# Routing gates spread inside SBUF, and a residual added by the DMA path, in a convolution block with four experts

## The chip, the cores and the metric

The kernel runs on the 8 cores of one Trainium2 chip; each core takes 4 of the 32 images and none talks to another. The metric is the device time in microseconds of the slowest core, and a kernel's time is the median of its runs. The engines of a core are named as in the profile: PE (matrix multiply; PEld its weight loads), DVE (vector), ACT (activations), POOL (GpSimd) and SP, which here only issues DMAs.

## The reference

Every pixel is a token with 256 channels (inputs 32 x 256 x 80 x 80, float32). Cut to what matters:

```python
x_in   = silu(bn1(einsum('bchw,oc->bohw', x, w1)))        # 256 -> 128 channels
tokens = x_in as (N, 128)
logits = tokens @ router_w.T + router_b                   # 4 experts
topw, topi = top_k(softmax(logits), 2); topw /= topw.sum()
wd     = zeros(N, 4) with topw put at topi                # two gates of four are not zero
ye     = silu(ebn(einsum('nc,eoc->neo', tokens, ew[:, :, :, 1, 1])))
moe    = einsum('neo,ne->no', ye, wd)                     # the four experts' sum, by gates
out    = silu(bn3(einsum('bchw,oc->bohw', moe, w3))) + x  # 128 -> 256 channels, residual
```

## The kernel before

A core's 25,600 tokens are cut into 50 chunks of 512 (`CHUNK`). Channels lie on the 128 partitions, tokens along the free axis. One chunk goes through these steps; n is its number, and the steps of the router run once for a pair of chunks.

- `load` (SP): 512 KB of x into one of 16 places of `x_ring`. The place is free when the residual of chunk n-16 has been added.
- `conv` (PE, L702), `token_silu` and `high_tokens` (ACT), `low_tokens` (DVE, L616): the tokens, kept as a high and a low part for the matmuls.
- `router` (PE), `turn_logits` (DVE), then small steps between POOL, DVE and ACT: `part_sums`, `whole_logits`, `differences`, `ties` (POOL), `who_beats` (DVE, L577), `ranks`, `flips`, `halves` (DVE), `signs`, `signed_logits` (POOL), `gaps` (DVE), `gap_tanh` (ACT), `turn_sign`, `weights` (POOL, L427), and `turn_gates` (DVE, L611), which leaves the pair's gates in `weight_T`, 128 partitions of 32 values.
- The gates must then stand on all 128 partitions, as `gates` (four chunk slots of 2 halves x 4 experts x 256 tokens on each partition). `gates_to_rows` (SP, L321) writes `weight_T` to `gates_dram` in DRAM, 16 KB; `gates_to_all` (SP) waits for that and reads it back twice for each chunk: experts 2 and 3 into partitions 0, 32, 64 and 96 (L329, 16 KB), experts 0 and 1 broadcast into all partitions (L332, 512 KB). `spread_rows` (DVE, L638) copies the rows of experts 2 and 3 from the first partition of each block of 32 to the other 31, with a stream shuffle in place. `SPREAD = 2` is the number of experts treated that way.
- `expert0` to `expert3` (PE, L687, L688 and L690) into the four banks of `ps_y`, and `expert_silu0` to `expert_silu3` (ACT, L496).
- `mul01` (DVE, L622, into `acc`): experts 0 and 1 by their gates, when `gates_in` says that the broadcast has landed. `mul23` (DVE, L622, back into `ps_y`): experts 2 and 3. `add_pairs` (DVE, L649) adds the two into `acc`; `last_add` (POOL, L436) adds the two halves of `acc` into `mix`.
- `output0` and `output1` (PE, L746) and `output_silu0` and `output_silu1` (ACT, L505), into one of five places of `out_ring`.
- `residual` (POOL, L441): `out_ring` plus `x_ring`, one 128 x 1024 instruction. `store` (SP, L345) sends the chunk out. For the last two chunks (`LATE_SUMS`) DVE adds the residual instead (L663).

`expert0` and `expert1` of chunk n overwrite what `mul01` of chunk n-1 reads, so PE waits for it (`low_products`); `expert2` waits for `sums_made`, the semaphore of `add_pairs`. The last eight chunks or so have no `conv` beside them, since it runs about eight chunks ahead.

Each engine works through a list written out beforehand. `program_order` sorts the steps by n minus a lead in chunks; the leads stand in one table for each engine:

```python
DVE_ORDER = {..., "turn_gates": 1.1972, "spread_rows": -0.5, "mul01": -0.5656, "mul23": -0.6386, "add_pairs": -1.0647}
POOL_ORDER = {..., "weights": -0.0596, "last_add": -2.5, "residual": -5.4882}
SP_ORDER = {"load": 13.7136, "gates_to_rows": 2.8502, "gates_to_all": 2.6221, "store": -3.1718}
```

A step with lead 1.2 stands in the list 1.2 chunks ahead of its chunk's number, one with -0.5 half a chunk behind it. An engine goes on to the next step of its list when the one ahead of it has been issued, so a step that waits holds up all behind it.

## Time and profile before

| | |
|---|---|
| median of 3 runs | 386.35 us (386.05 to 389.86) |
| the profiled execution | 390.16 us |
| its span on the slowest core (4) | 388.6 us (cores: 371.1 to 388.6) |
| PE busy | 357.2 us, 92% |
| DVE busy | 318.9 us, 82% |
| ACT busy | 263.5 us, 68% |
| POOL busy | 238.4 us, 61% |
| HBM read, written | 53.79 MB, 26.62 MB |

The span runs from the first to the last instruction of a core. Matmuls are pipelined and their ends are modelled, so a busy PE is not PE at its peak. An L number is a line of the kernel before. DMA times run from issue to landing.

### The profile page before, as it was taken

Reading aid. Unit: us, or ns where it says so; the run is one execution under the profiler, and the core shown is the slowest. Engines: PE = TensorE matmul, PEld = TensorE weight load, DVE = VectorE, ACT = ScalarE, POOL = GpSimd, SP = SyncE. Lnnn points to the kernel's source line nnn. Section 1 sums busy time; section 2 is a strip of 40 time slices with the busy share of each in tenths; the row PEclk is TensorE's granted clock in tenths of the full one; section 3 lists DMA queues with packets and bytes.
Section 4 is the critical chain, followed back from the end, with each engine's and each line's share of the span. In section 5 each row is a group of like instructions: output and inputs, shape, how many; then the busy total and the mean of one; then the engine's idle time right before and its main releaser. Section 6 shows DMA issues by size and latency. Waiting matters only on the chain.

```text
span 388.6 us, 5989 instructions; the slowest of 8 cores (371.1 to 388.6 us)
## 1 busy us (share of the span) xinstructions
PE 357.2 (92%) x1231; PEld 217.6 (56%) x1231; DVE 318.9 (82%) x496; ACT 263.5 (68%) x431; POOL 238.4 (61%) x310
## 2 busy tenths in 40 slices
PE   5999999999999999999899999989799999877792
PEld 4456566666656556566456665555366655444460
DVE  3258799999898789898689889878679899997783
ACT  1467677787877677777477868767477777666651
POOL 4333357678576575676566757747466677766743
PEclk9899999999999999999899999999899999999987
DMA  7974747799998977989788888998896667668854
GB/s 192 314 255 116 197 133 214 210 262 199 224 270 194 232 247 188 256 215 222 234 209 235 229 215 247 215 196 178 236 214 198 193 166 177 132 195 164 191 191 162
DMA packets 46587, 80.80 MB, mean 208 GB/s; under 512 B 6472, under 2 KB 8648, under 8 KB 46552
## 3 DMA queue, kind: packets, MB, share of 16 engines
q1 hardware_dynamic: 46264, 79.90, 78.1%
q10 hardware_dynamic: 288, 0.52, 0.5%
q14 instruction: 24, 0.20, 0.2%
q8 instruction: 11, 0.18, 0.2%
HBM read 53.79 MB, written 26.62 MB: 207 GB/s over the span
## 4 chain that ended last, share of the span: by engine, by line
PE 39%; DMA 35%; DVE 10%; issue 8%; ACT 4%; SPq 2%; DVEq 1%; POOL 0%; ACTq 0%; POOLq 0%
DMA gates<-gates_dram 22%; DMA gates_dram<-weight_T 11%; PE ps_tok L702 9%; PE ps_y L687 6%; PE ps_out L746 6%; PE ps_y L690 5%; PE ps_y L688 5%; PE ps_mix L746 4%; DVE ps_y L622 4%; DVE acc L622 3%; ACT ps_y L496 2%; DMA x_ring<-x 2%; PE ps_logits L718 2%; PE ps_logits L720 2%; SPq L329 1%
## 5 line engine op out<-in xcount | busy, mean ns | idle before, releaser
L496 ACT ACTIVATE ps_y<-ps_y,shift 128x512 f32<-128x512 f32 x200 | 132.1, 662 | 32.0 <-PE ps_y L690 28.3
L436 POOL TENSOR_TENSOR mix<-acc 128x512 f32<-128x512 f32 x50 | 64.9, 1297 | 104.1 <-DVE acc L649 104.1
L687 PE MATMUL ps_y<-tok_hi,wT_hi 128*128 128x512 f32 x200 | 105.9, 529 | 18.7 <-DVE acc L622 15.0
L441 POOL TENSOR_TENSOR out_ring<-out_ring,x_ring 128x1024 f32<-128x1024 f32 x48 | 114.1, 2376 | 0.1
L622 DVE TENSOR_TENSOR acc<-ps_y,gates 128x1024 f32<-128x1024 f32 x50 | 61.0, 1220 | 37.0 <-DMA gates<-gates_dram 36.9
L702 PE MATMUL ps_tok<-x_ring,w1T 128*128 128x512 f32 x176 | 84.5, 603 | 1.6 <-DMA x_ring<-x 1.0
L690 PE MATMUL ps_y<-tok_lo,wT_hi 128*128 128x512 f32 x200 | 79.7, 398 | 0.0
L688 PE MATMUL ps_y<-tok_hi,wT_lo 128*128 128x512 f32 x200 | 79.4, 397 | 0.0
L687 PEld LDWEIGHTS ps_y<-tok_hi,wT_hi 128*128 128x128 f32 x200 | 38.4, 192 | 67.8 <-issue 65.2
L638 DVE STREAM_SHUFFLE gates<-gates 128x1024 f32<-128x1024 f32 x50 | 67.3, 1347 | 0.0
L622 DVE TENSOR_TENSOR ps_y<-ps_y,gates 128x1024 f32<-128x1024 f32 x50 | 61.3, 1227 | 6.1 <-ACT ps_y L496 5.8
L649 DVE TENSOR_TENSOR acc<-ps_y,acc 128x1024 f32<-128x1024 f32 x50 | 60.6, 1212 | 0.5 <-issue 0.2
L481 ACT ACTIVATE ps_tok<-ps_tok,shift 128x512 f32<-128x512 f32 x44 | 29.1, 662 | 45.5 <-PE ps_tok L702 45.5
L702 PEld LDWEIGHTS ps_tok<-x_ring,w1T 128*128 128x128 f32 x176 | 33.4, 191 | 43.3 <-issue 41.5
L746 PE MATMUL ps_out<-mix,w3T 128*128 128x512 f32 x100 | 53.4, 617 | 1.1 <-POOL mix L436 1.1
L746 PE MATMUL ps_mix<-mix,w3T 128*128 128x512 f32 x100 | 51.2, 592 | 0.1
L688 PEld LDWEIGHTS ps_y<-tok_hi,wT_lo 128*128 128x128 f32 x200 | 38.4, 192 | 16.1 <-issue 12.1
L505 ACT ACTIVATE out_ring<-ps_out,shift 128x512 f32<-128x512 f32 x50 | 34.5, 690 | 17.5 <-PE ps_out L746 17.5
L690 PEld LDWEIGHTS ps_y<-tok_lo,wT_hi 128*128 128x128 f32 x200 | 38.0, 190 | 8.8
L505 ACT ACTIVATE out_ring<-ps_mix,shift 128x512 f32<-128x512 f32 x50 | 34.4, 688 | 9.7 <-PE ps_mix L746 9.5
L616 DVE TENSOR_TENSOR tok_lo<-ps_tok,tok_hi 128x512 fp32r<-128x512 f32 x44 | 29.8, 677 | 8.0 <-ACT tok_hi L487 8.0
L718 PE MATMUL ps_logits<-tok_hi,router_both 128*128 128x256 f32 x100 | 27.5, 297 | 0.6 <-DVE tok_lo L616 0.6
(75 smaller groups left out, 311.4 us busy)
## 6 DMA issues: line engine op xcount, KB each, us to landing
gates<-gates_dram SPq DMA_DIRECT2D x50, 512.0 KB, 8.1
x_ring<-x SPq DMA_DIRECT2D x48, 512.0 KB, 7.1
out<-out_ring SPq DMA_DIRECT2D x46, 512.0 KB, 5.9
out<-out_ring SPq DMA_DIRECT2D x8, 256.0 KB, 3.2
x_ring<-x SPq DMA_DIRECT2D x4, 256.0 KB, 8.7
gates<-gates_dram SPq DMA_DIRECT2D x50, 16.0 KB
gates_dram<-weight_T SPq DMA_DIRECT2D x25, 16.0 KB, 3.4
late_raw<-w_late ACTq DMA_DIRECT2D x1, 384.0 KB, 6.2
```

The lines of the kernel that those rows point to most:

```text
L436: nc.gpsimd.tensor_tensor(mix[:, n % 2], acc[:, n % 2, 0], acc[:, n % 2, 1], ALU.add)\
L441: nc.gpsimd.tensor_tensor(out_ring[:, :, out_place(n)], out_ring[:, :, out_place(n)], x_ring[:, :, x_place(n)], ALU.add).then_inc(res_adde ...
L496: silu = nc.scalar.activation(ps_y[:, e], ps_y[:, e], ACT.Silu, bias=shift[:, 1 + e:2 + e])
L505: nc.scalar.activation(out_ring[:, j, out_place(n)], output_bank(j)[:, :], ACT.Silu, bias=shift[:, 1 + E + j:2 + E + j]).then_inc(out_silu ...
L622: return nc.vector.tensor_tensor(where.rearrange("p e (h c) -> p e h c", h=2), ps_y[:, e:e + 2].rearrange("p e (h c) -> p e h c", h=2), ga ...
L638: nc.vector.stream_shuffle(rows, rows, [0] * BLOCK).then_inc(rows_spread, 1)
L649: nc.vector.tensor_tensor(acc[:, n % 2], ps_y[:, 2:4], acc[:, n % 2], ALU.add).then_inc(sums_made, 1)
L687: nc.tensor.matmul(where, wT_hi[:, m0 + k], hi[k], start=(k == 0), stop=False)
L688: nc.tensor.matmul(where, wT_lo[:, m0 + k], hi[k], start=False, stop=False)
L690: last = nc.tensor.matmul(where, wT_hi[:, m0 + k], lo[k], start=False, stop=(k == len(hi) - 1))
L702: last = nc.tensor.matmul(token_bank(n)[:, :], w1T[:, k], x_ring[:, k, x_place(n)], start=(k == 0), stop=(k == KC - 1))
L746: nc.tensor.matmul(output_bank(j)[:, :], w3T[:, j], mix[:, n % 2], start=True, stop=True)\
```

## The change

All four experts' gates now go the way that those of experts 2 and 3 went, without DRAM. `gates_to_rows` copies `weight_T` within SBUF into partitions 0, 32, 64 and 96 of `gates`, four DMAs for a pair of chunks, each with both chunks and all experts (16 KB). `gates_to_all` is gone. `spread_rows` runs two shuffles for a chunk, one for each pair of experts, each of the shape of the one before.

`mul23` writes into `acc`, which is twice as large, instead of `ps_y`, and `expert2` of the next chunk waits for `mul23`. `add_pairs` moves from DVE to POOL, in SBUF.

`residual` is no longer a POOL instruction but a DMA that POOL issues: it reads x from `x_ring` and adds it into `out_ring`. `load` and `store` wait for its landing. The memset of `gates` at the start covers all of it. The leads of several steps differ.

```diff
-            "output0": -2.9084, "output1": -3.1104, "conv": 7.8794}
+            "output0": -3.08, "output1": -3.1104, "conv": 7.8794}
-             "output_silu0": -2.0012, "output_silu1": -2.4936}
+             "output_silu0": -2.46, "output_silu1": -2.4936}
-             ... "turn_gates": 1.1972, "spread_rows": -0.5, "mul01": -0.5656,
-             "mul23": -0.6386, "add_pairs": -1.0647}
+             ... "turn_gates": 1.1972, "spread_rows": -0.09, "mul01": -0.5656,
+             "mul23": -0.58}
-              ... "last_add": -2.5, "residual": -5.4882}
+              ... "add_pairs": -2.76, "last_add": -2.92, "residual": -4.47}
-SP_ORDER = {"load": 13.7136, "gates_to_rows": 2.8502, "gates_to_all": 2.6221, "store": -3.1718}
+SP_ORDER = {"load": 13.7136, "gates_to_rows": 2.8502, "store": -3.0}
...
             def load(n):
-                    sp.wait_ge(res_added, n - X_CHUNKS + 1)
+                    before = n - X_CHUNKS
+                    sp.wait_ge(res_added[before % 2], 16 * (before // 2 + 1))
...
             def gates_to_rows(n):
                 sp.wait_ge(gates_turned, pair(n) + 1)
-                sp.dma_start(gates_dram[slot].rearrange("n h e (b c) -> (n h e b) c", c=BLOCK), weight_T[:, slot])\
-                    .then_inc(gates_out, 16)
+                at = n % GATE_SLOTS
+                for head in range(0, P, BLOCK):
+                    sp.dma_start(gates[head:head + 1, at:at + 2].rearrange("p n h e (b c) -> p (n h e b) c", c=BLOCK),
+                                 weight_T[:, pair(n) % PAIR_SLOTS]).then_inc(rows_in[at // 2], 16)
-            def gates_to_all(n):
...
             def store(n):
-                        sp.wait_ge(res_added, n + 1)
+                        sp.wait_ge(res_added[n % 2], 16 * (n // 2 + 1))
...
+            def add_pairs(n):
+                pool.wait_ge(high_products, n + 1)
+                nc.gpsimd.tensor_tensor(acc[:, n % 2, 0:2], acc[:, n % 2, 0:2], acc[:, n % 2, 2:4], ALU.add)\
+                    .then_inc(sums_made, 1)
...
             def residual(n):
+                if n >= 2:
+                    pool.wait_ge(res_added[n % 2], 16 * (n // 2))
                 pool.wait_ge(out_silu[CO - 1], n + 1)
-                nc.gpsimd.tensor_tensor(out_ring[:, :, out_place(n)], out_ring[:, :, out_place(n)],
-                                        x_ring[:, :, x_place(n)], ALU.add).then_inc(res_added, 1)
+                pool.dma_start(out_ring[:, :, out_place(n)], x_ring[:, :, x_place(n)], accum_op=ALU.add)\
+                    .then_inc(res_added[n % 2], 16)
...
-            nc.gpsimd.memset(gates[:, :, :, E - SPREAD:], 0.0)
+            nc.gpsimd.memset(gates[:, :, :, :], 0.0)
...
             def mul01(n):
-                dve.wait_ge(gates_in[n % GATE_SLOTS], 16 * (n // GATE_SLOTS + 1))
+                dve.wait_ge(rows_spread[0], n + 1)
...
             def spread_rows(n):
-                dve.wait_ge(rows_in[n % GATE_SLOTS], 16 * (n // GATE_SLOTS + 1))
-                rows = gates[:, n % GATE_SLOTS, :, E - SPREAD:]
-                nc.vector.stream_shuffle(rows, rows, [0] * BLOCK).then_inc(rows_spread, 1)
+                if n % 2 == 0:
+                    dve.wait_ge(rows_in[n % GATE_SLOTS // 2], 16 * (P // BLOCK) * (n // GATE_SLOTS + 1))
+                for h in range(E // 2):
+                    rows = gates[:, n % GATE_SLOTS, :, 2 * h:2 * h + 2]
+                    nc.vector.stream_shuffle(rows, rows, [0] * BLOCK).then_inc(rows_spread[h], 1)
...
-                products(n, 2, ps_y[:, 2:4]).then_inc(high_products, 1)
+                products(n, 2, acc[:, n % 2, 2:4]).then_inc(high_products, 1)
-            def add_pairs(n):
-                dve.wait_ge(high_products, n + 1)
-                nc.vector.tensor_tensor(acc[:, n % 2], ps_y[:, 2:4], acc[:, n % 2], ALU.add).then_inc(sums_made, 1)
...
                 elif n >= 1 and e == 2:
-                    pe.wait_ge(sums_made, n)
+                    pe.wait_ge(high_products, n)
```

## Rows read from the trace of the kernel before

**Rows 1.** The head of the page: the span, and busy time by engine.

```profile
span 388.6 us, 5989 instructions; the slowest of 8 cores (371.1 to 388.6 us)
PE 357.2 (92%) x1231; PEld 217.6 (56%) x1231; DVE 318.9 (82%) x496; ACT 263.5 (68%) x431; POOL 238.4 (61%) x310
```

**Rows 2.** The chain that ended last, 60 to 96 us: start, length, what.

```profile
81.41 1.72 PE ps_tok L702 x4
...
88.10 1.72 PE ps_tok L702 x4
```

**Rows 3.** Timeline of PE: start, length, engine, line, operation, idle time before.

```profile
30.16 0.79 PE L687 MATMUL ps_y<-tok_hi,wT_hi 128*128 128x512 f32 x1
...
319.14 0.79 PE L687 MATMUL ps_y<-tok_hi,wT_hi 128*128 128x512 f32 x1
...
369.30 0.47 PE L687 MATMUL ps_y<-tok_hi,wT_hi 128*128 128x512 f32 x1 [2.24 <-DVE acc L622]
```

**Rows 4.** Who waited for whom: us in total, times, longest.

```profile
DVE acc L622 <- DMA gates<-gates_dram: 36.9, 25, 3.9
...
PE ps_y L687 <- DVE acc L622: 15.0, 15, 2.7
...
POOL weight L427 <- POOL turned_sign L417: 5.2, 24, 0.6
```

**Rows 5.** The chain that ended last, 145 to 166 us.

```profile
146.83 3.45 DMA gates_dram<-weight_T
...
150.34 0.53 SPq L329
...
150.92 7.46 DMA gates<-gates_dram
...
158.54 1.24 DVE acc L622
```

**Rows 6.** The tile weight_T: duration of the issue in ns, and its landing.

```profile
L321 SPq DMA_DIRECT2D gates_dram<-weight_T x25: 332/332/343, 26.7 to 358.1; - x25
...
DMA to landing us min/median/max: 1.4/3.4/5.5
```

**Rows 7.** Groups by line and shape: count, busy us, mean ns, idle before.

```profile
L441 POOL TENSOR_TENSOR out_ring<-out_ring,x_ring 128x1024 f32<-128x1024 f32 x48 | 114.1, 2376 | 0.1
...
L638 DVE STREAM_SHUFFLE gates<-gates 128x1024 f32<-128x1024 f32 x50 | 67.3, 1347 | 0.0
L436 POOL TENSOR_TENSOR mix<-acc 128x512 f32<-128x512 f32 x50 | 64.9, 1297 | 104.1 <-DVE acc L649 104.1
L622 DVE TENSOR_TENSOR ps_y<-ps_y,gates 128x1024 f32<-128x1024 f32 x50 | 61.3, 1227 | 6.1 <-ACT ps_y L496 5.8
L622 DVE TENSOR_TENSOR acc<-ps_y,gates 128x1024 f32<-128x1024 f32 x50 | 61.0, 1220 | 37.0 <-DMA gates<-gates_dram 36.9
L649 DVE TENSOR_TENSOR acc<-ps_y,acc 128x1024 f32<-128x1024 f32 x50 | 60.6, 1212 | 0.5 <-issue 0.2
...
L577 DVE TENSOR_SCALAR beats<-diff 128x128 f32<-128x128 f32 x25 | 19.4, 776 | 2.3 <-POOL diff L396 2.3
```

**Rows 8.** Two stretches: PE, PEld, DVE, ACT, POOL busy; PEclk, DMA share, GB/s.

```profile
10.00:20.00 10.00, 9.36 (x25) 4.26 (x24) 2.31 (x4) 5.13 (x8) 3.91 (x5) 0.89 0.98 316
60.00:100.00 40.00, 40.00 (x145) 25.28 (x144) 38.81 (x59) 30.88 (x51) 28.42 (x37) 1.00 0.85 219
```

**Rows 9.** The tile beats on DVE: duration in ns, least, median, greatest.

```profile
L577 DVE TENSOR_SCALAR beats<-diff x25: 185/646/1912, 20.3 to 338.4; 128x128 f32<-128x128 f32 x25
```

**Rows 10.** The tensor out: SP's issue of its stores, ns.

```profile
L345 SPq DMA_DIRECT2D out<-out_ring x54: 372/418/1222, 63.8 to 385.3; - x54
```

**Rows 11.** Waits of SP's own queue.

```profile
SPq L318 <- DVE weight_T L611: 155.2, 25, 8.8
```

**Rows 12.** DMA issues: size each, median us to landing.

```profile
x_ring<-x SPq DMA_DIRECT2D x48, 512.0 KB, 7.1
out<-out_ring SPq DMA_DIRECT2D x46, 512.0 KB, 5.9
```

More of the change, by code:

```diff
@@ L46 @@
 GATE_SLOTS = 4
-SPREAD = 2
 PAIR_SLOTS = 2
@@ L66 @@
 PE_ORDER = {"router": 5.3253, "expert0": -0.1947, "expert1": -0.8039, "expert2": -0.9119, "expert3": -1.0701,
-            "output0": -2.9084, "output1": -3.1104, "conv": 7.8794}
+            "output0": -3.08, "output1": -3.1104, "conv": 7.8794}
 ACT_ORDER = {"token_silu": 8.4562, "high_tokens": 8.1367, "gap_tanh": 1.8324,
              "expert_silu0": 0.4357, "expert_silu1": 0.0636, "expert_silu2": -0.2745, "expert_silu3": -0.4022,
-             "output_silu0": -2.0012, "output_silu1": -2.4936}
+             "output_silu0": -2.46, "output_silu1": -2.4936}
 DVE_ORDER = {"low_tokens": 7.467, "turn_logits": 4.8838, "ranks": 3.5821, "who_beats": 4.36,
-             "flips": 2.9923, "halves": 3.3364, "gaps": 2.1927, "turn_gates": 1.1972, "spread_rows": -0.5, "mul01": -0.5656,
-             "mul23": -0.6386, "add_pairs": -1.0647}
+             "flips": 2.9923, "halves": 3.3364, "gaps": 2.1927, "turn_gates": 1.1972, "spread_rows": -0.09, "mul01": -0.5656,
+             "mul23": -0.58}
 POOL_ORDER = {"part_sums": 3.0382, "whole_logits": 3.0208, "differences": 2.8629, "ties": 2.5664,
-              "signs": 1.1823, "weights": -0.0596, "signed_logits": 1.0272, "turn_sign": -0.0115, "last_add": -2.5,
-              "residual": -5.4882}
-SP_ORDER = {"load": 13.7136, "gates_to_rows": 2.8502, "gates_to_all": 2.6221, "store": -3.1718}
+              "signs": 1.1823, "weights": -0.0596, "signed_logits": 1.0272, "turn_sign": -0.0115, "add_pairs": -2.76, "last_add": -2.92,
+              "residual": -4.47}
+SP_ORDER = {"load": 13.7136, "gates_to_rows": 2.8502, "store": -3.0}
 LATE_TURN_AT = (-3.0075, -1.0769)
@@ L134, in moe_conv_kernel @@
         gates = sb("gates", [P, GATE_SLOTS, 2, E, HALF])
-        acc = sb("acc", [P, 2, 2, CHUNK])
+        acc = sb("acc", [P, 2, E, CHUNK])
         mix = sb("mix", [P, 2, CHUNK])
@@ L237, in moe_conv_kernel @@
         gates_turned = sem("gates_turned")
-        gates_out = sem("gates_out")
-        gates_in = [sem(f"gates_in{n}") for n in range(GATE_SLOTS)]
-        rows_in = [sem(f"rows_in{n}") for n in range(GATE_SLOTS)]
-        rows_spread = sem("rows_spread")
+        rows_in = [sem(f"rows_in{n}") for n in range(GATE_SLOTS // 2)]
+        rows_spread = [sem(f"rows_spread{h}") for h in range(E // 2)]
         expert_done = [sem(f"expert_done{e}") for e in range(E)]
@@ L348, in _ @@
             sp.dma_start(par[:, :], params).then_inc(params_in, 16)
-            ops = {"load": load, "gates_to_rows": gates_to_rows, "gates_to_all": gates_to_all, "store": store}
+            ops = {"load": load, "gates_to_rows": gates_to_rows, "store": store}
             for n in range(FIRST_LOADS):
                 load(n)
-            chunks = {"load": range(FIRST_LOADS, n_chunks), "gates_to_rows": pairs, "gates_to_all": every, "store": every}
+            chunks = {"load": range(FIRST_LOADS, n_chunks), "gates_to_rows": pairs, "store": every}
             for name, n in program_order(SP_ORDER, chunks):
@@ L449, in _ @@
                 .then_inc(late_folded, 1)
-            nc.gpsimd.memset(gates[:, :, :, E - SPREAD:], 0.0)
+            nc.gpsimd.memset(gates[:, :, :, :], 0.0)
             ops = {"part_sums": part_sums, "whole_logits": whole_logits,
                    "signed_logits": signed_logits, "differences": differences, "residual": residual,
-                   "turn_sign": turn_sign, "ties": ties, "signs": signs, "weights": weights, "last_add": last_add}
-            chunks = dict.fromkeys(ops, pairs) | {"last_add": every, "residual": range(n_pool_sums)}
+                   "turn_sign": turn_sign, "ties": ties, "signs": signs, "weights": weights, "add_pairs": add_pairs, "last_add": last_add}
+            chunks = dict.fromkeys(ops, pairs) | {"add_pairs": every, "last_add": every, "residual": range(n_pool_sums)}
             for name, n in program_order(POOL_ORDER, chunks):
@@ L653, in _ @@
                    "flips": flips, "halves": halves, "gaps": gaps, "turn_gates": turn_gates, "low_tokens": low_tokens,
-                   "mul01": mul01, "mul23": mul23, "add_pairs": add_pairs}
-            chunks = dict.fromkeys(ops, pairs) | dict.fromkeys(("spread_rows", "low_tokens", "mul01", "mul23", "add_pairs"), every)
+                   "mul01": mul01, "mul23": mul23}
+            chunks = dict.fromkeys(ops, pairs) | dict.fromkeys(("spread_rows", "low_tokens", "mul01", "mul23"), every)
             for name, n in program_order(DVE_ORDER, chunks, [(LATE_LOW_AT[g], "low_late", g) for g in range(2)]):
```

17 lines of the change are left out of this document (3 added, 14 removed).

## The prediction

> **What bounds the kernel now.** I read the views in this order: the head of the page and the cores, the chain by time, the starts of each chunk's first expert matmul, the waits, then costs by line.
>
> The profiled execution took 390.16 us, its slowest core (4) 388.6 [rows 1]; 1.56 us lie around the span. The median of the three timed runs is 386.35, so this execution is 3.81 us above it, and I come back to that at the end of the sum. PE is busy 92% of the span, but the share says little; what a chunk costs when nothing holds PE up is read from the chain: the conv matmuls of two successive chunks start at 81.41 and 88.10 [rows 2], so 6.69 us a chunk, with PE on the chain throughout.
>
> The first matmul of expert 0 starts at 30.16 for chunk 0, at 319.14 for chunk 41 (the last conv is just ahead of it, so from there PE has less to do), and at 369.30 for chunk 49, the last [rows 3]. After a start of 30.2 us that gives three stretches:
> - 41 chunks in 288.98 us; at 6.69 they would take 274.3. **14.7 us of stalls.**
> - 8 chunks without conv in 50.16 us, 6.27 each.
> - a tail of 19.3 us to the end.
>
> The waits name the stall: mul01 on DVE (L622, out acc) waits 36.9 us in 25 instances for the DMA gates<-gates_dram, that is once a pair of chunks, and PE's first expert matmul waits 15.0 us for mul01 [rows 4]. The chain shows one turn of the loop [rows 5]: the 16 KB write to gates_dram from 146.83, 3.45 us; SP's issue, 0.53; the broadcast load, 7.46; mul01 at 158.54. After mul01 and mul23 comes the next turn_gates, and the next write. A pair has 13.38 us at PE's pace; the two DMAs and the issue alone take 11.4 here.
>
> **The change part by part.**
>
> *Gates path.* The round trip through DRAM goes (11.4 us in that instance). In its place SP issues four copies of 16 KB into partitions 0, 32, 64 and 96. No such copy stands in the trace; the nearest row is the write to gates_dram from the same source with the same 16 KB: 1.4 us to landing at best, 3.4 median, 5.5 at worst, and 0.33 us per issue [rows 6]. The last of four lands 1.0 us later: 2.4 to 6.5, I take 4.4. Then come two shuffles of 1.35 us [rows 7] instead of one. What must be covered: by DVE's order turn_gates of a pair is followed by spread_rows, mul01 and mul23 of the chunk before the pair, 2x1.347 + 1.220 + 1.227 = 5.1 us [rows 7], before the first spread_rows of the new pair wants the rows. 4.4 is below 5.1, 6.5 is not. So the wait usually vanishes and can come back as up to 1.4 us a pair when loads or stores are queued ahead of the copies. Behind spread_rows' new wait on DVE stand low_tokens and both products, and behind those PE. Price without any cover: 4.4 us a pair against 11.4 now.
>
> *DVE.* One shuffle more (+1.347), add_pairs away (-1.212): +0.135 us a chunk; mul23 writes SBUF where mul01 does already, 1.220 against 1.227, nothing [rows 7]. In 60 to 100 us, with PE at its pace, DVE is busy 38.81 of 40 us [rows 8], 6.49 per 6.69 us. It becomes 6.62. About 0.3 of it is who_beats (L577), 185 ns at best [rows 9] and 776 on average [rows 7], once a pair. So DVE fits under PE, with 1% to spare by its busy time, and makes up for no late rows.
>
> *POOL.* residual (128x1024 from two SBUF inputs, 2.376 us [rows 7]) goes; add_pairs, the same shape from the same memory, comes: zero net by that row (1.212 is DVE's price). Busy in 60 to 100 us is 28.42 of 40 [rows 8], 4.75 a chunk. last_add now waits for its own engine's add_pairs; a POOL instruction behind its own engine's semaphore loses 5.2/24 = 0.2 us (L427) [rows 4]; some 0.24 us a chunk of such waits stay among the router's steps and 0.2 comes for last_add, 0.44 us a chunk in the end. So POOL needs **5.2 us + X**, X being what one DMA issue costs POOL. POOL issues no DMA in this trace. Lower bound: SP's issue of a transfer of the same 128 x 2 x 512 shape, 0.42 us median [rows 10]. Upper bound: the 2.376 us of the pass over the same data that it replaces. I take an estimate nearer the issue than the pass: 0.42, times 3 streams over 2 (two sources, one target), times what POOL's pace is to DVE's on one shape (2.376/1.212 = 1.96), 1.2 us. POOL then needs 6.4 of 6.69.
>
> The Trainium skill ("DMA: Bandwidth & Descriptors", Specifications) puts the first byte of a POOL-issued DMA at about 1 us, which it lays to POOL's building of descriptors; by that the sum would be 6.2 and the forecast the same. No row here shows it.
>
> What stands behind the issue in POOL's order: residual of chunk n sits between last_add(n+1) and add_pairs(n+2), and ahead of turn_sign and weights of a pair, for which turn_gates waits. It waits for the output silu of its chunk, done about one chunk's time after the mix. Between signed_logits and weights of a pair POOL has one issue, one add_pairs, one last_add and two small ones, 1.2 + 2.4 + 1.3 + 0.7 = 5.6 us; DVE has a spread and two products, 5.1, and more, in the meantime. That is as near to even as the totals.
>
> *DMA engines.* gates<-gates_dram (512 KB and 16 KB a chunk) goes. The accumulating 512 KB comes, and 64 KB a pair in 128-byte pieces, small. Loads alone run at 316 GB/s with share 0.98 [rows 8]: 0.524 MB is 1.63 us of all engines. In 60 to 100 us the share is 0.85, 5.69 us a chunk for three such transfers, 1.9 each. Nothing in the trace accumulates: 1.63 us if it costs a plain pass, 3.26 if both operands are read one after the other. Taking 2.5, since neither operand comes from HBM: 5.69 - 1.9 + 2.5 + 0.1 = 6.4 of 6.69; with 3.26, 7.15.
>
> *SP.* Two issues a chunk and the wait for gates_out go; four issues a pair come. load and store now wait for a DMA's landing instead of POOL's instruction. SP already stands 155.2 us at L318 waiting for turn_gates [rows 11]; what is queued behind a store that waits is gates_to_rows of six chunks later. A residual issued some two chunk times ahead covers a landing like those of now (stores 5.9 us median, loads 7.1 [rows 12]); I count nothing. *Start:* the memset of gates covers twice as much, while POOL is busy only 3.91 us between 10 and 20 [rows 8]: nothing. *PE:* expert 2 now waits for mul23, 1.2 us earlier than for add_pairs; nothing is counted for it beyond the 14.7.
>
> *Tail.* After the last mul23 come add_pairs, last_add and output one after the other. add_pairs on POOL costs 2.376 - 1.212 = 1.2 more [rows 7], a semaphore 0.2, and a POOL issue that may be in its way some 0.2: +1.6.
>
> **The sum, on the profiled execution.** Steady stretch: with DVE, POOL and the DMA engines all within 5% of PE, I count half of the 14.7 us as recovered: -7.3. Stretch without conv: DVE's four long instructions, 5.14 us, are now the longest chain there (POOL 2.376 + 0.2 + 1.297 + X = 5.07); I take 5.5 a chunk for 6.27: 8 x 5.5 = 44.0, -6.2. Tail: +1.6. Total -11.9, so 378.3 for this execution. Of its 3.8 us above the median I count half as stalls that are recovered as well, so the median falls by 10.0: **376.3 us**, 2.6% faster. Best case: all 14.7, 5.14 a chunk (-9.0), tail +1.4, -22.3: 368 (the 3.8 then gone too).
>
> **The rivals.**
> - *POOL becomes the bound* (slower). For: 5.2 + X leaves only 1.5 us, and an issue with three streams of 256 rows may cost more. Against: SP's issue is 0.42. It decides from X = 1.5 (PE's pace) and costs the gain from about 1.8. At X = 2.0: 41 x 7.2 = 295.2 (+6.2), 8 x 5.87 (-3.2), tail +2.2: 395. At the upper bound 2.4: +22.6, 0, +2.6: 415. It would show as a POOL with no idle time and turn_gates waiting for weights.
> - *The accumulation fills the DMA engines, or the rows come late* (no change). At 3.26 us a transfer: 41 x 7.15 = 293 (+4), -6.2, +1.6: 389.6 for the profiled execution, 386 to 389 for the median. Late rows give the same: 1.4 us a pair in the 20 pairs up to chunk 41 is 28 us at the worst landing each time, and half of that would be 14, as much as the 14.7 of now.
>   The Trainium skill ("Collectives: The Full Stack", The bandwidth ceiling) says that an add in the DMA path needs two source reads per piece and so runs at about half a copy's rate; that is this rival's 3.26, where the one-pass price would leave DMA at 5.5. No row here shows which.
> - *The gates were hidden anyway*: then PE's stalls come from elsewhere, and the time is 386 plus 1.6. Against: 36.9 and 15.0 us of named waits. Small, in the second rival's share.
>
> **How the numbers follow.** Forecast 0.52, POOL 0.30 (nearly all of it slower), DMA or rows 0.18 (mostly no change, small parts on either side). Faster by over 1% 0.53, within 1% 0.17, slower by over 1% 0.30; 1% is about what a measurement of this kernel can tell from no change. Range 368 to 400: the best case at the low end; the high end is the POOL rival at X = 2.1, beyond which and below 368 I leave 0.15 to 0.2.
>
> **What would show it.** Right: no wait of mul01 for a DMA of over 5 us in total; expert 0 at 6.7 to 6.9 us a chunk from 60 to 300; 5.2 to 5.8 a chunk without conv; a POOL issue of 0.8 to 1.5 us; HBM reads down by half. Wrong: POOL's busy share above 95%, DMA share at 0.98 between 60 and 300, DVE's shuffles idle before them for the rows, or shuffles much over 1.35 us. An issue on POOL above 1.8 us makes the forecast wrong by itself.

## The result, and the profile of the changed kernel

The changed kernel takes **377.11 us**, the median of 4 runs (376.54 to 378.74). The kernel before, run beside it, took 387.69 (4 runs, 386.05 to 389.86). The ratio is 0.972, 95% interval 0.968 to 0.977, so 2.8% faster. Here and below, medians and ratios leave out runs in which the cores of one die showed a lower granted clock and a longer span; of the two kernels that take 440 to 457 us both runs are given, as the states are hard to tell apart there.

The head of the page and its DMA queues, to be read beside [rows 1]:

```profile
span 377.2 us, 6060 instructions; the slowest of 8 cores (369.4 to 377.2 us)
PE 348.4 (92%) x1231; PEld 218.8 (58%) x1231; DVE 317.6 (84%) x546; ACT 263.8 (70%) x431; POOL 307.0 (81%) x360
...
q1 hardware_dynamic: 42864, 54.10, 48.0%
q0 software_dynamic: 13056, 25.17, 38.1%
...
HBM read 26.76 MB, written 26.21 MB: 140 GB/s over the span
```

HBM reads are halved. PE's share stays 92%: PE does the same work in a shorter span, and the share doesn't show where the 11.4 us of span went. POOL rises from 61% to 81%. The starts of chunk 0, chunk 41 (no conv from there) and chunk 49 on PE, beside [rows 3]:

```profile
30.44 0.79 PE L678 MATMUL ps_y<-tok_hi,wT_hi 128*128 128x512 f32 x1
...
307.12 0.79 PE L678 MATMUL ps_y<-tok_hi,wT_hi 128*128 128x512 f32 x1
...
356.66 0.47 PE L678 MATMUL ps_y<-tok_hi,wT_hi 128*128 128x512 f32 x1 [3.23 <-DVE acc L615]
```

These starts, read in the same way on each kernel's slowest core, in us:

```
                    start   41 chunks   8 chunks without conv   tail   span
before  (core 4)    30.16    288.98            50.16            19.27  388.6
after   (core 6)    30.44    276.68            49.54            20.53  377.2
difference          +0.28    -12.30            -0.62            +1.26  -11.4
```

Nearly all of the gain is in the steady stretch. It is also a gain in evenness: the eight cores took 276.4 to 289.0 us for it before, and 274.6 to 276.8 after. Since the slowest core is the time, the core with the worst stalls set the old one. In the median of the eight cores the 41 chunks fall from 283.0 to 274.7, and the eight without conv don't move (48.3 and 48.4). The windows, beside [rows 8] (PE, PEld, DVE, ACT, POOL busy; PEclk, DMA share, GB/s), the second with PE never idle:

```profile
60.00:100.00 40.00, 38.14 (x137) 23.68 (x136) 37.24 (x60) 29.14 (x48) 33.94 (x43) 1.00 0.92 216
100.00:140.00 40.00, 40.00 (x146) 25.48 (x145) 36.22 (x64) 31.09 (x52) 35.87 (x44) 1.00 1.02 248
320.00:356.00 36.00, 27.26 (x93) 16.70 (x92) 28.94 (x47) 23.69 (x38) 33.26 (x32) 1.00 0.80 180
```

From 320 on, POOL is the busiest engine (33.26 of 36) and PE waits. The waits, beside [rows 4]: no product waits for a DMA any longer; the first shuffle of a pair does, three times. DVE's longest, for POOL's diff, costs PE nothing in the steady stretch; PE's two are taken up below.

```profile
DVE beats L570 <- POOL diff L381: 25.7, 21, 1.7
...
PE ps_y L678 <- DVE acc L615: 11.5, 7, 3.2
...
DVE gates L634 <- DMA gates<-weight_T: 4.8, 3, 3.1
...
PE ps_tok L693 <- DVE tok_lo L609: 4.6, 3, 1.9
```

The costs, beside [rows 7] (the fourth line is POOL's issue of the accumulating DMA, the price X), and then the copies of weight_T beside [rows 6] (issue, and landing):

```profile
L418 POOL TENSOR_TENSOR acc<-acc 128x1024 f32<-128x1024 f32 x50 | 141.3, 2825 | 5.0 <-DVE acc L615 5.0
L634 DVE STREAM_SHUFFLE gates<-gates 128x1024 f32<-128x1024 f32 x100 | 134.5, 1405 | 0.0
L615 DVE TENSOR_TENSOR acc<-ps_y,gates 128x1024 f32<-128x1024 f32 x100 | 119.1, 1230 | 1.6 <-ACT ps_y L489 1.1
...
L434 POOL DMA_DIRECT2D out_ring<-x_ring x48 | 57.8, 1204 | 19.4 <-DVE acc L615 11.6
L427 POOL TENSOR_TENSOR mix<-acc 128x512 f32<-128x512 f32 x50 | 63.9, 1278 | 5.8 <-POOL acc L418 5.6
```

```profile
L318 SPq DMA_DIRECT2D gates<-weight_T x100: 469/595/2147, 27.0 to 347.7; - x100
...
DMA to landing us min/median/max: 2.0/4.4/5.9
```

add_pairs (L418) reads 2.83 us instead of the 2.38 of that shape because the profile lets it start before the issue ahead of it has ended: in the timeline below an issue runs from 320.34 for 1.20 and add_pairs from 321.12 for 2.83. The two together take 3.61, which is the issue plus 2.41; with no issue ahead of it (at 357.80) add_pairs reads 2.38. So the issue costs POOL its whole 1.20 and nothing is hidden.

Two questions were left for experiments: why the steady stretch recovered nearly everything where half was forecast, and what two stops of 2.1 us in it are; and why the stretch without conv hardly moved.

### The profile page after: what moved, and what is told of

The parts are those of the page before. It is cut to its first block, busy times and chain, and to the rows that moved or that the text cites. A ratio compares the mean times of both kernels' runs of the same rounds, so it can differ in the third digit from the quotient of the medians.

```text
span 377.2 us, 6060 instructions; the slowest of 8 cores (369.4 to 377.2 us)
## 1 busy us (share of the span) xinstructions
PE 348.4 (92%) x1231; PEld 218.8 (58%) x1231; DVE 317.6 (84%) x546; ACT 263.8 (70%) x431; POOL 307.0 (81%) x360
## 3 DMA queue, kind: packets, MB, share of 16 engines
q0 software_dynamic: 13056, 25.17, 38.1%
## 4 chain that ended last, share of the span: by engine, by line
PE 75%; issue 7%; POOL 6%; DVE 3%; DMA 3%; ACT 3%; SPq 1%; POOLq 1%; DVEq 0%; ACTq 0%
PE ps_tok L693 20%; PE ps_y L678 10%; PE ps_y L679 10%; PE ps_y L681 9%; PE ps_mix L737 9%; PE ps_out L737 9%; POOL acc L418 3%; PE ps_logits L709 3%; PE ps_logits L711 3%; DMA gates<-weight_T 3%; SPq L318 1%; POOL out_ring L434 1%; DVE acc L615 1%; PE ps_mix L693 1%; PE ps_out L693 1%
## 5 line engine op out<-in xcount | busy, mean ns | idle before, releaser
L418 POOL TENSOR_TENSOR acc<-acc 128x1024 f32<-128x1024 f32 x50 | 141.3, 2825 | 5.0 <-DVE acc L615 5.0
L634 DVE STREAM_SHUFFLE gates<-gates 128x1024 f32<-128x1024 f32 x100 | 134.5, 1405 | 0.0
L615 DVE TENSOR_TENSOR acc<-ps_y,gates 128x1024 f32<-128x1024 f32 x100 | 119.1, 1230 | 1.6 <-ACT ps_y L489 1.1
L678 PE MATMUL ps_y<-tok_hi,wT_hi 128*128 128x512 f32 x200 | 96.6, 483 | 11.6 <-DVE acc L615 11.5
L681 PE MATMUL ps_y<-tok_lo,wT_hi 128*128 128x512 f32 x200 | 78.8, 394 | 0.0
L434 POOL DMA_DIRECT2D out_ring<-x_ring x48 | 57.8, 1204 | 19.4 <-DVE acc L615 11.6
L427 POOL TENSOR_TENSOR mix<-acc 128x512 f32<-128x512 f32 x50 | 63.9, 1278 | 5.8 <-POOL acc L418 5.6
L737 PE MATMUL ps_out<-mix,w3T 128*128 128x512 f32 x100 | 51.4, 595 | 3.8 <-POOL mix L427 3.6
L498 ACT ACTIVATE out_ring<-ps_out,shift 128x512 f32<-128x512 f32 x50 | 34.4, 688 | 17.6 <-PE ps_out L737 17.6
L681 PEld LDWEIGHTS ps_y<-tok_lo,wT_hi 128*128 128x128 f32 x200 | 37.9, 189 | 8.5
L737 PEld LDWEIGHTS ps_mix<-mix,w3T 128*128 128x128 f32 x100 | 19.0, 190 | 24.3 <-issue 24.3
```

What stands on the lines that cost most here:

```text
L418: nc.gpsimd.tensor_tensor(acc[:, n % 2, 0:2], acc[:, n % 2, 0:2], acc[:, n % 2, 2:4], ALU.add)\
L427: nc.gpsimd.tensor_tensor(mix[:, n % 2], acc[:, n % 2, 0], acc[:, n % 2, 1], ALU.add)\
L434: pool.dma_start(out_ring[:, :, out_place(n)], x_ring[:, :, x_place(n)], accum_op=ALU.add)\
L498: nc.scalar.activation(out_ring[:, j, out_place(n)], output_bank(j)[:, :], ACT.Silu, bias=shift[:, 1 + E + j:2 + E + j]).then_inc(out_silu ...
L615: return nc.vector.tensor_tensor(where.rearrange("p e (h c) -> p e h c", h=2), ps_y[:, e:e + 2].rearrange("p e (h c) -> p e h c", h=2), ga ...
L634: nc.vector.stream_shuffle(rows, rows, [0] * BLOCK).then_inc(rows_spread[h], 1)
```

## Experiments: which part of the change is needed

Three of these kernels are after with one part undone, one is before with one part of the change. But for the leads of the moved steps, none of them got leads of its own, so a better order could make each of them faster than measured here.

**The gates alone sent back through DRAM.** after, with `gates_to_rows` writing to `gates_dram`, `gates_to_all` reading it back, and one shuffle a chunk.

```diff
+            def gates_to_all(n):
+                sp.dma_start(gates[0:P:BLOCK, ...], ...)      # experts 2 and 3, four partitions
+                sp.dma_start(gates[:, ...], ...to_broadcast([P, 2, E - SPREAD, HALF]))
```

> The changed kernel, but with the gates again through DRAM (write, broadcast load for experts 0 and 1, one shuffle for 2 and 3); the POOL add and the accumulating residual stay. Theory A (the new gates path brings the gain, the other two parts only make room for it): nothing of the gain is left, and the DMA engines now carry both the broadcast and the accumulation, 5.69 + 2.99 = 8.7 us a chunk against PE's 6.69, so 430 to 470 us. Rival B (the gain comes from taking work off DVE and POOL, DMA time overlaps): 377 us or a little less, as DVE has one shuffle less.

Measured: 451.7 and 440.3 us; the profile is of the first. Waits of its slowest core:

```profile
DVE acc L630 <- DMA gates<-gates_dram: 70.6, 37, 4.7
...
DVE gates L646 <- DMA gates<-gates_dram: 67.7, 28, 5.3
```

The two queues hold 59.6% and 30.9% of the 16 engines, and both shuffles and products wait for the gates again. The time lies in the range of theory A, though the 41 chunks took 7.8 to 8.3 us each in the mean of a core, not 8.7. So the new gates path is needed beside the other two parts. How much of the loss is the round trip and how much the fuller DMA engines, this run doesn't separate.

**The DMA residual alone.** before, with only `residual` made a DMA.

```diff
-                nc.gpsimd.tensor_tensor(out_ring..., out_ring..., x_ring..., ALU.add).then_inc(res_added, 1)
+                pool.dma_start(out_ring..., x_ring..., accum_op=ALU.add).then_inc(res_added[n % 2], 16)
```

> The kernel before with one part of the change: the residual as an accumulating DMA issued by POOL. Theory A: the stall for the gates stays and the DMA engines get 2.99 us a chunk on top of 5.69, 8.7 in all: 430 to 470 us. Rival B (POOL's relief brings the gain): 375 to 383 us. If DMA time is no limit and the gates stall is untouched: 386 us.

Measured: 457.1 and 450.5 us. POOL, which it was to relieve, waits:

```profile
POOL mix L437 <- DVE acc L652: 184.6, 50, 7.9
```

The kernel before took 386.6 and 387.1 beside it. So the accumulating DMA taken alone costs 63 to 70 us; it pays here only together with the gates' new path, which takes the broadcast off the DMA engines.

**The residual back on POOL.** after, with `residual` an instruction again, beside add_pairs.

```diff
-                pool.dma_start(out_ring..., x_ring..., accum_op=ALU.add).then_inc(res_added[n % 2], 16)
+                nc.gpsimd.tensor_tensor(out_ring..., out_ring..., x_ring..., ALU.add).then_inc(res_added, 1)
```

> The changed kernel, but with the residual as a POOL instruction instead of a DMA. Theory A: POOL needs 5.2 + 2.4 = 7.6 us a chunk instead of some 6.4, over PE's 6.69, and sets the pace: 41 x 7.6 + 8 x 7 + 50 = 415 to 420 us, POOL without idle time. Rival B (POOL's order has slack, its waits are absorbed): under 385 us.

Measured: 445.1 us (442.9 to 447.3), ratio 1.151 (1.126 to 1.175), far above the 415 to 420 that POOL's own work gave. The windows 60 to 140 show what was left out: POOL is at 35.3 of 40, DVE at 40.0 and 37.9.

```profile
60.00:100.00 40.00, 33.94 (x121) 20.53 (x119) 40.00 (x51) 26.01 (x42) 35.33 (x38) 1.00 0.41 121
```

DVE is not working all that time. The tile flip, a 128x32 instruction of 0.14 us (ns, least, median, greatest):

```profile
L581 DVE TENSOR_SCALAR flip<-rank x25: 126/2297/2306, 32.2 to 401.5; 128x32 f32<-128x32 f32 x25
```

It is held through a whole POOL instruction in most of its 25 turns. Over all cores it is held in 136 of 200 turns, and in each of these a POOL instruction had begun 0.12 to 0.26 us before it; in 44 turns POOL's instruction began after it, and it took 0.23 us at most. (Two more began 0.05 and 0.22 us into one and were not held.) The misses of this expectation are the first sight of what stops DVE in the changed kernel too.

**add_pairs back on DVE.** after, with `mul23` in PSUM again and add_pairs on DVE.

```diff
-                nc.gpsimd.tensor_tensor(acc[:, n % 2, 0:2], acc[:, n % 2, 0:2], acc[:, n % 2, 2:4], ALU.add)
+                nc.vector.tensor_tensor(acc[:, n % 2, 0:2], ps_y[:, 2:4], acc[:, n % 2, 0:2], ALU.add)
```

> The changed kernel, but with add_pairs on DVE and mul23 back into PSUM. Theory A: DVE, busy 36.1 of 40 us between 140 and 180 (6.0 a chunk), gets 1.13 to 1.21 more, 7.2 a chunk, and sets the pace: 41 x 7.2 + 8 x 6 + 50 = 393 to 397 us. Rival B (POOL is the tighter engine, and relieving it of 2.9 us a chunk gains more than DVE loses): 370 to 377 us.

Measured: 390.9 us, ratio 1.011 (1.006 to 1.015). The first of the windows:

```profile
60.00:100.00 40.00, 39.80 (x143) 24.61 (x142) 40.00 (x68) 30.62 (x51) 20.36 (x32) 1.00 0.93 225
```

DVE is busy 40.00 of 40 in both windows from 60 to 140 and POOL 20.4 and 20.1; flip is not held here (0.18 us at most). With two shuffles and the adds DVE is the bound, at 7.0 us a chunk where theory A counted 7.2. Undoing any one of the three parts loses the whole gain. Not run were the new gates path as the only change, and the shifted leads by themselves.

## Experiments: the two stops of the steady stretch

In after a chunk of the steady stretch takes 6.67 us from the start of its expert 0 to that of the next, but the step from chunk 5 to 6 takes 8.8 on all eight cores, and that from 39 to 40 on cores 1, 2 and 6. The timeline of DVE and then of POOL at the first (start, length, engine, line, operation):

```profile
63.27 3.51 DVE L583 TENSOR_SCALAR flip<-rank 128x32 f32<-128x32 f32 x1 [0.19 <-issue]
```

```profile
63.10 1.20 POOL L434 DMA_DIRECT2D out_ring<-x_ring  x1 [0.45 <-DVE acc L615]
63.88 2.85 POOL L418 TENSOR_TENSOR acc<-acc 128x1024 f32<-128x1024 f32 x1
```

flip, 0.14 us elsewhere, starts while POOL builds its DMA and ends (66.78) when add_pairs ends (66.73). In the kernel `flips` waits for no semaphore. low_tokens behind it is late, and the next conv waits 1.9 us. The second stop is not in every execution: the two kernels below that change nothing ahead of the last pairs (the last pair earlier, chunk 47 earlier) have the first on every core, and the second on none. The theory was that DVE can't get a port that POOL holds; the rival, that loads or rows cause the loss and flip only shows it.

```diff
-             "flips": 2.9923, ...
+             "flips": 3.25, ...
```

> The changed kernel, with DVE's flips one place earlier in its list, ahead of turn_gates instead of behind it. In the changed kernel expert 0 loses 2.1 us at chunk 5 on every core (at chunk 39 too on three of eight), where flips, 0.14 us as a rule, took 3.5 us: it started while POOL built its descriptors and ended with the add_pairs behind them. Theory A (a DVE instruction that needs POOL's way into SBUF waits for all that POOL has going): flips is now through before POOL's issue at chunk 5, 2 us less, 374 to 375.5 us. Rival B (the loss at chunk 5 comes from loads or rows, and flips only shows it): 376.5 to 378 us.

Measured: 374.35 us (372.3 to 374.4), ratio to before 0.971 (0.966 to 0.976). Both stops are gone on every core: the 41 chunks take 272.6 us on all eight, and flip is never above 0.32 on any core; on the slowest:

```profile
L583 DVE TENSOR_SCALAR flip<-rank x25: 161/175/193, 23.7 to 330.5; 128x32 f32<-128x32 f32 x25
```

after was not run beside it, so the gain is read from the steps, 2.1 us a stop. The same instruction, moved to where POOL has not begun ahead of it (in 198 of 200 turns), isn't held, and the rival falls.

To overlap with POOL is not enough, though. In after, flip meets a POOL instruction in 78 of its 200 turns on eight cores, and 11 are held, for 3.26 to 3.52 us: the turn beside chunk 5 on every core and the one beside chunk 39 on three. In all 11, POOL's issue had begun 0.16 to 0.41 us before flip, with add_pairs right behind it. In 64 others POOL had begun 0.05 us before flip at most, or after it, and flip took 0.22 us at most. Three on core 1 began 0.14 to 0.27 us into such an issue and were not held, nor were 12 in the kernel with the adds on DVE, 0.31 to 1.17 us into an issue that has no add_pairs behind it. So it counts who begins first and what follows the issue; where exactly the hold sets in stays open.

The Trainium skill ("SBUF — State Buffer", Who interferes with whom) describes an exclusive lock of a port pair that DVE shares with POOL: tensor_scalar can take both ports in its two-port modes, and whoever issues first holds the pair for its whole instruction while the other is blocked. The order in the 11 held turns agrees, and so do the 64 free ones; the three on core 1 don't fit by their recorded starts, and no row shows in which mode flip ran. Here the hold spans two POOL instructions, the issue and the add behind it.

## Experiments: the stretch without conv

The timeline of POOL in after, one pair of chunks, from one issue to the second next:

```profile
320.34 1.20 POOL L434 DMA_DIRECT2D out_ring<-x_ring  x1 [0.30 <-issue]
321.12 2.83 POOL L418 TENSOR_TENSOR acc<-acc 128x1024 f32<-128x1024 f32 x1
323.46 0.69 POOL L390 TENSOR_TENSOR sign<-flip,half 128x32 f32<-128x32 f32 x1
324.15 1.28 POOL L427 TENSOR_TENSOR mix<-acc 128x512 f32<-128x512 f32 x1
325.39 0.25 POOL L361 TENSOR_TENSOR part_sum<-turned_logits 128x32 f32<-128x32 f32 x1
...
326.74 0.45 POOL L381 TENSOR_TENSOR diff<-diff,tie 128x128 f32<-128x128 f32 x1
327.30 1.20 POOL L434 DMA_DIRECT2D out_ring<-x_ring  x1
...
333.35 1.20 POOL L434 DMA_DIRECT2D out_ring<-x_ring  x1 [0.30 <-issue]
```

13.0 us a pair with no idle time but what its own semaphores and issuing cost. The router's steps are in it: without them, at the very end, two chunks take 344.62 to 354.95, 10.3 us or 5.16 a chunk. The theory is that POOL paces this stretch; the rival is that the row copies do (four issues of 0.6 us and a landing).

**Half of the row copies issued by ACT.**

```diff
-                for head in range(0, P, BLOCK):                 # SP
+                for head in range(0, P // 2, BLOCK):            # SP; the other two: act.dma_start in other_rows
```

> The changed kernel, with two of the four row copies of a pair issued by ACT instead of SP, which brings the last copy some 1.2 us sooner after turn_gates. Theory A (in the eight chunks without conv POOL sets the pace, 13.0 us a pair with no idle time): no change, 376.5 to 378 us, last pairs again 13 us. Rival B (the rows' landing, 6.6 us after turn_gates, sets that pace): 1.2 us less in each of four pairs, 372 to 373 us.

Measured: 377.1 and 379.7 us, ratio to before 0.984 (0.976 to 0.991), hardly to be told from after's 0.972 (0.968 to 0.977). Landing falls from 4.4 to 3.2 us in the median; the last eight steps take 47.8 to 49.4 against 47.9 to 49.5. So the stretch as a whole doesn't move, but its steps do: the last falls to 5.2 to 5.6 us (6.3 to 7.9 in after), where the rows land sooner, and the first rises to 6.0 to 7.2 (5.0 to 5.1 in after). On three cores two early steps of the steady stretch rise to about 8 us. ACT standing in its list at the new wait would explain both rises. So the run speaks against the rows as the pace of every pair and for them in the last; the two effects were not taken apart.

**ties and who_beats as one comparison on DVE.** ties (0.45 us on POOL) adds a tiny tie-breaker to the differences and who_beats then compares with zero; one comparison with the negated tie-breaker does both.

```diff
-                nc.gpsimd.tensor_tensor(diff[...], diff[...], tie..., ALU.add)              # POOL, ties
-                nc.vector.tensor_scalar(beats[...], diff[...], 0.0, None, ALU.is_gt)         # DVE
+                nc.vector.tensor_tensor(beats[...], diff[...], tie..., ALU.is_gt)            # DVE; tie = -TINY
```

> The changed kernel, with ties and who_beats in one DVE instruction (a comparison of diff with the negative tie values), so POOL has one instruction of 0.46 us and a wait of 0.14 less in each pair. Theory A (POOL paces the eight chunks without conv): 0.6 us less in each of four pairs there and nothing in the steady stretch, 374 to 375.5 us. Rival B (the comparison now has two SBUF inputs and is held up by POOL; DVE loses more than POOL gains): 378 to 385 us. If the rows set the pace: 377 us.

Measured: 372.3 us (372.2 to 374.9), ratio to before 0.970 (0.964 to 0.976). The last eight steps take 47.0 to 48.4 us (after: 47.9 to 49.5), and the 41 chunks 272.0 to 272.1 on all cores: the two stops are gone here too, and no flip starts more than 0.05 us into a POOL instruction. Theory A is half right: in the median of the cores the last eight steps fall by 1.2 us, where it counted 2.4, and in the steady stretch, where it counted nothing, 2.1 to 4.2 us of stops go.

**The last pair's router steps earlier.** On core 6 of after the last step takes 7.9 us: the chain there has the rows of chunks 48 and 49.

```profile
344.73 0.27 DVE weight_T L604
...
347.74 4.97 DMA gates<-weight_T
```

DVE then stands 3.1 us for them. The theory is that these rows are late; the rival, that POOL paces the end whatever the order.

```diff
+LAST_PAIR = ("signs", "signed_logits", "gaps", "gap_tanh", "turn_sign", "weights", "turn_gates", "gates_to_rows")
-         ("router", 6): 0.9498}
+         ("router", 6): 0.9498} | {(name, 48): -0.5 for name in LAST_PAIR}
```

> The kernel after with the last pair's late router steps half a chunk earlier in every list, so that POOL makes the weights of chunks 48 and 49 ahead of one add_pairs and one last_add, and DVE turns them ahead of two products. Theory A (at the end the new rows of the last pair are late: turn_gates at 344.7, landed near 352.7, DVE idle 3.1 us for them on the slowest core): that core's last step (chunk 48 to 49) falls from 7.9 to about 6 us and the others' from 6.5 to about 5.5, the median falls by 0.5 to 1.5 us, to 375.5 to 376.5. Theory B (POOL paces the end whatever the order): the last eight steps still sum to 48 to 49.6 us and the median stays at 377 within 0.5.

Measured: 373.7 and 374.3 us, ratio to before 0.969 (0.960 to 0.978). On cores 0 to 3 the last step falls to 4.5 to 4.8 us (6.3 to 6.7 in after), and the last eight to 46.4 to 47.3 (47.9 to 48.6), by 0.5 to 2.1 us. So theory A holds for the last pair, and theory B's 48 to 49.6 whatever the order does not; that POOL paces the pairs ahead of the last rests on its timeline and on the ties' move. The time fell by more than A's 0.5 to 1.5 us: in this profile no core has the stop at chunk 39, which cost the slowest core of after 2.1 us. Late rows at the end are a cost of the longer way from turn_gates to landed rows, and of POOL making the weights late.

**Chunk 47's output and residual earlier.** In the tail POOL issues the residual of 47 (364.58) just ahead of the last add_pairs (365.35); bringing it forward was to take it out of the way.

```diff
+         ("output0", 47): -1.0, ("output1", 47): -1.0, ("output_silu0", 47): -1.0,
+         ("output_silu1", 47): -1.0, ("residual", 47): -0.54}
```

> The changed kernel, with output, output silu and residual of chunk 47 (the last one that POOL's DMA adds) brought forward by a chunk, so that the last add_pairs on POOL no longer stands behind an issue that waits for ACT. Theory A (the tail lost 2 us there: the last mul23 ended at 363.3, its add_pairs began at 365.35): 374.5 to 375.5 us. Rival B (the end is set by the landing of the last stores): 376.5 to 378 us.

Measured: 380.4 to 384.9 us, ratio to before 0.990 (0.984 to 0.996), slower than after. (In the highest of these, which is the profiled one, core 6 began its first expert matmul at 40.6, some 9 us after the others.) The tail did fall, to 16.6 to 18.1 us, but the last step rose to 9.9 to 11.7. PE's timeline shows why:

```profile
363.39 1.10 PE L738 MATMUL ps_out<-mix,w3T 128*128 128x512 f32 x2 [2.62 <-POOL mix L428]
...
366.81 0.80 PE L679 MATMUL ps_y<-tok_hi,wT_hi 128*128 128x512 f32 x1
```

output0 of 47 now stands ahead of the first expert of 49 in PE's list and waits there for POOL's mix. The edit moved the wait to an engine with more behind it.

## Experiments: what the accumulation costs, and the best version

**A plain copy in place of the accumulating DMA.** It leaves out the addition, so the output is x alone.

```diff
-                pool.dma_start(out_ring..., x_ring..., accum_op=ALU.add)
+                pool.dma_start(out_ring..., x_ring...)
```

> The kernel after with the POOL-issued DMA made a plain copy of x_ring over out_ring; the residual addition is left out, so the output is x itself. It measures what the accumulation costs beside a plain copy of the same 48 transfers on the same queue. Theory A (the second read in the DMA path is the price): the queue's share falls from 38.1% to about 17 to 22% of the 16 engines' span, since a packet of 2 KB then takes about what a load's does, and landing falls from 6.3 to 4 to 5 us; the issue on POOL stays at 1.2 us, as it depends on the shape and not on the operation; the time stays within 1% of the kernel after (373 to 379), because POOL and PE set the pace and not the DMA engines. Theory B (the queue that POOL feeds is slow by itself): share and landing stay as they were. Theory C (the accumulation needs more descriptors): the issue falls to 0.6 to 0.9 us and the end stretch gets 2 to 4 us shorter.

Measured: 367.7 and 372.0 us, ratio to before 0.958 (0.948 to 0.968). The page's queue, the group of the issue and add_pairs, and the landing:

```profile
q0 software_dynamic: 6912, 25.17, 17.6%
...
L418 POOL TENSOR_TENSOR acc<-acc 128x1024 f32<-128x1024 f32 x50 | 121.0, 2419 | 4.4 <-DVE acc L615 3.4
L434 POOL DMA_DIRECT2D out_ring<-x_ring x48 | 35.9, 748 | 36.1 <-ACT out_ring L498 27.1
...
out_ring<-x_ring POOLq DMA_DIRECT2D x48, 512.0 KB, 4.5
```

The same bytes as a copy take half the packets (6912 for 13056), 17.6% of the engines for 38.1%, and a landing of 4.5 for 6.3 us; and the issue on POOL falls from 1.20 to 0.75. Theories A and C both hold, A for the engines and C for POOL. The time fell by more than A allowed: on the slowest core of each kernel the 41 chunks take 4.2 us less, as both stops are gone (flip takes 0.22 us at most), and the last stretch 3.9 less. An accumulated chunk took 0.381 x 377.2 / 48 = 2.99 us of all engines, a copied one 0.176 x 370.5 / 48 = 1.36. The eight chunks without conv fall to 43.8 to 45.7 us. That is 3.9 to 4.7 us less on the same cores. POOL's issue alone would give 8 x 0.46 = 3.7, and the rows land sooner (3.1 for 4.4 us), with a last step of 5.0 to 5.3. The two causes were not taken apart here.

**Two and three edits together.** flips earlier and ties on DVE; then the last pair as well.

> The kernel after with both edits that gained alone: flips earlier in DVE's list (374.4 alone) and ties and who_beats as one comparison on DVE (372.3 alone). Theory A (both remove the same two 2.1 us stops, and only the ties' move takes work from POOL): no gain beside the ties alone, 371.5 to 373. Theory B (they add): 369 to 371.

Measured: 372.2 us (371.4 to 372.8 in six runs), ratio to before 0.964 (0.959 to 0.969). With the ties moved, the flips' move adds nothing: the 41 chunks take 272.0 to 272.1 us on every core either way, so both remove the same stops.

> The kernel after with flips earlier, ties on DVE and the last pair's late router steps half a chunk earlier. Theory A (POOL's work in the end is the pace, and the order of the last pair matters little): 371 to 373, as with the ties alone. Theory B (with less work on POOL the last pair's rows are what is left): the last eight steps fall from 47.1 to 45 to 46 us, the time to 370 to 371.

Measured: **370.6 us** (370.2 to 371.1 in five runs), ratio to before 0.960 (0.955 to 0.965), against 0.972 for the change alone. The 41 chunks take 272.0 to 272.1 us and the last eight 45.4 to 45.5 on every core, so theory B holds. This is the fastest version here that does the whole computation.

```
                          41 chunks   8 without conv   tail    (slowest core, us)
after                       276.68        49.54        20.53
flips earlier               272.62        48.59        17.81
ties on DVE                 272.03        47.40        20.91
all three edits             272.10        45.38        19.03
plain copy                  272.52        45.69        19.76
```

## Why the prediction came out near the time

376.3 was forecast and 377.1 measured; for the profiled execution 378.3 and 378.7. The sign and the mechanism of the gain were right, and the total is near because two terms missed by about as much in opposite directions (5.0 us too little, 5.6 too much). That they cancel is luck.

- **Steady stretch, -7.3 counted, -12.3 measured: mis-sized.** "I count half of the 14.7 us as recovered" had no row behind the half. That the round trip was the stall is read from the waits, which are gone in after and back with the gates through DRAM; no run took away the round trip alone. Once the round trip was gone, nothing else stalled PE but the two held flips: 272.6 us without them, a little below the 274.3 of 41 chunks at 6.69, as the pace is 6.67 and the first two steps are shorter. DVE is busy 36.0 to 36.2 of 40 us in the windows from 100 to 260 where 6.62 a chunk was counted (39.6 of 40): who_beats, 776 ns on average [rows 7], takes 184 to 384 ns now, 0.27 us a chunk, half of the difference; the other half was not traced.
- **Stretch without conv, -6.2 counted, -0.6 measured: the step that failed.** "DVE's four long instructions, 5.14 us, are now the longest chain there (POOL 2.376 + 0.2 + 1.297 + X = 5.07)" left out the router's steps, which POOL still runs there up to chunk 48, although the POOL part had them in its 5.2. POOL's four terms were right (5.16 measured without the router), with it 6.5 a chunk for the first pairs; the prediction's own 5.2 + 1.2 = 6.4 would have given no gain here. The pair of 13.0 us and the ties' move show POOL as the pace, and the plain copy fits that; the last pair's rows came on top. In the median of the cores nothing was gained at all (48.3 and 48.4).
- **Tail, +1.6 counted, +1.3 measured, by luck.** The slowest cores are different ones: on core 4 alone the tail grew by 0.6, on core 6 alone by 2.7, and on four cores (0, 1, 5 and 7) it is 17.8 to 17.9 in both kernels. On core 6 of after the last add_pairs ends 4.8 us after mul23 (363.33 to 368.16) for 2.4 of its own: the issue of chunk 47's residual, counted at 0.2, stood ahead of it, waited for its output silu until 364.58 and took 1.19. Why four cores pay nothing was not traced.
- **X, 1.2 estimated, 1.20 measured**, in all 48 issues 1.18 to 1.32. The first rival's point of 1.5 was not reached. The estimate was lucky in its making: it multiplied streams and paces, while the plain copy shows that the 0.75 is the price of the shape and 0.46 that of the accumulation.
- **The accumulating transfer, 2.5 counted, 2.99 measured, the two-read end of 3.26 the nearer.** The share rose to 1.02 in the window from 100 to 140 and PE still lost nothing, since loads lead by 13.7 chunks and what waits for the landings is SP (23.2 us at its stores, 22.5 at its loads). The second rival's condition came, its price did not. The Trainium skill ("Collectives: The Full Stack", The bandwidth ceiling) has, for the add of a ReduceScatter, two source reads per chunk and about half a copy's rate; 2.99 against 1.36 here is a factor of 2.2 and agrees.
- **Row copies, 4.4 us to the last landing counted, 6.6 measured** (median of the 25 pairs, from the end of turn_gates), just beyond the 6.5 of the worst case; in one pair turn_gates starts at 198.14 and four issues from 198.43 take 3.06. The issue of such a copy takes 0.6 us, not the 0.33 of the write to DRAM [rows 6]. In the steady stretch it was hidden, as the cover of 5.1 us was too small a count: DVE also does low_tokens and a turn_logits there, and the new pair's first shuffle starts at 205.76, 7.6 us after turn_gates. Only at the end did it show, 4.8 us of waits.
- **One more shuffle, one add less on DVE, and HBM reads halved** came as counted. Shuffles are 1.41 in the mean against 1.35; the median is 1.37, and the longest, 4.5, is one behind a held flip.
- **The signs.** Right came: no product waits for a DMA, POOL's issue at 1.2, HBM reads halved, and expert 0 at 6.67, just under the 6.7 to 6.9. Not the stretch without conv, 6.2 a chunk for 5.2 to 5.8. One sign of being wrong came without harm: a DMA share of 1.00 to 1.02 in the windows from 100 to 260.

What stays open: how the copy's 0.46 us and its sooner landing share the 4 us of the last stretch; why the same two stops vanish when ties leaves POOL or the issue gets shorter, beyond that no flip then starts more than 0.05 us into a POOL instruction; and how much of the gain a retuned order of the parts alone could reach.

## What to carry to other kernels

Count an engine's work again for each stretch: a sum that holds where another engine is the bound is not the sum where that engine has gone quiet, and small steps (here some 2.7 us a pair of router steps) decide it. A transfer moved off an engine isn't free for that engine when it issues it: measure issue and packets for the very kind of transfer, as adding doubled the packets and cost POOL 0.46 us more than copying. Where cores stall unevenly, as here, the slowest core sets the time: size the gain on that core by what else could hold it up, not by a fraction. And compare a stretch on all cores, not on two different slowest ones.

## What the hardware showed that was not expected

- A DVE instruction of 0.14 us (flip) was held 3.5 us across the rest of POOL's DMA issue and the whole add behind it, when the issue had begun 0.14 us or more ahead of it (in 11 of 14 such turns); where flip began first, it was not held. With two long POOL instructions a chunk (the residual on POOL) the same instruction took 2.3 us in the median of 25, and DVE's 40.00 of 40 us there is partly made of such times.
- DVE's late residual in the tail, two instructions with both inputs in SBUF, took 5.27 us beside POOL's last add_pairs and last_add, and 2.35 in the kernel before, beside its last_add:

```profile
365.12 5.27 DVE L654 TENSOR_TENSOR out_ring<-out_ring,x_ring 128x512 f32<-128x512 f32 x2 [1.79 <-ACT out_ring L498]
```

- A mean DMA share of 1.02 of the 16 engines and a PE without a gap stand in the same 40 us. The full DMA path cost PE nothing here, where loads lead by 13.7 chunks.
